# State-space image kernel on eight cores: u turned in pairs of rows and stored as tokens, column chunks fetched by DMA, column sums in y's order, exponents of all chunks in SBUF

**Trace summary.** How to read it: one execution, slowest core, us unless ns; L and a number is a source line. 1 busy time by engine, 2 the same in 40 slices (tenths; PEclk the granted TensorE clock), 3 DMA queues, 4 the chain that set the end, 5 groups by cost and what they waited for, 6 DMA issues and landing times.

```text
span 1337.8 us, 44004 instructions; the slowest of 8 cores (1315.4 to 1337.8 us)
## 1 busy us (share of the span) xinstructions
PE 1224.8 (92%) x19096; PEld 878.6 (66%) x19096; DVE 805.6 (60%) x1392; ACT 645.4 (48%) x1494; POOL 426.3 (32%) x661
## 2 busy tenths in 40 slices
PE   4999999989989988889999999999899999898897
PEld 4887853456558755558997878534555586555587
DVE  4422249958864479965353122499587654799554
ACT  2544314446654457745125443145466544576451
POOL 5000000017666237765000000000166660576640
PEclk9999999989999989999659999999899999899999
DMA  6000000000000010040010000000100000100001
GB/s 112 2 1 1 1 0 1 0 19 11 4 3 2 3 25 4 4 73 2 13 37 1 1 1 2 1 0 0 26 4 4 3 3 2 26 4 4 2 3 48
DMA packets 33310, 15.25 MB, mean 11 GB/s; under 512 B 32288, under 2 KB 32864, under 8 KB 32992
## 3 DMA queue, kind: packets, MB, share of 16 engines
q1 hardware_dynamic: 31776, 12.14, 4.6%
q10 hardware_dynamic: 1344, 0.30, 0.1%
HBM read 6.10 MB, written 3.15 MB: 7 GB/s over the span
## 4 chain that ended last, share of the span: by engine, by line
PE 80%; DVE 11%; issue 4%; ACT 2%; DMA 1%; ACTq 1%; DVEq 0%; PEldq 0%
PE bank L982 9%; PE bank L710 7%; PE bank L698 7%; PE bank L925 7%; PE bank L890 6%; PE bank L869 5%; PE bank L911 5%; PE bank L965 5%; PE bank L758 4%; DVE arena L1486 4%; PE bank L787 4%; PE bank L1004 4%; PE bank L720 2%; PE bank L546 2%; PE bank L814 2%
## 5 line engine op out<-in xcount | busy, mean ns | idle before, releaser
L1309 POOL TENSOR_TENSOR arena<-arena 128x96 f32<-128x96 f32 x256 | 127.4, 516 | 362.7 <-ACTq L351 362.7
L390 POOL TENSOR_TENSOR arena<-arena 128x384 f32<-128x384 f32 x128 | 145.2, 1134 | 111.2 <-ACT arena L1212 96.4
L1608 DVE TENSOR_TENSOR r<-a,tri 128x768 f16<-128x768 f16 x256 | 166.0, 649 | 1.1 <-PE bank L890 0.9
L1309 POOL TENSOR_TENSOR arena<-ecum,arena 128x96 f32<-128x96 f32 x256 | 135.3, 560 | 85.5 <-PE bank L965 70.9
L890 PE MATMUL bank<-r,after 128*128 128x384 f16 x512 | 127.2, 329 | 14.2 <-DVE arena L390 10.5
L1128 ACT ACTIVATE arena<-arena 96x256 f32<-96x256 f32 x256 | 136.7, 536 | 0.5
L1080 ACT ACTIVATE arena<-bank,bias 128x384 f32<-128x384 f32 x144 | 83.7, 581 | 102.9 <-PE bank L698 99.4
L1465 DVE COPY arena<-bank 96x384 f32<-96x384 f32 x48 | 39.3, 818 | 152.7 <-PE bank L710 152.5
L1486 DVE SCALAR_TENSOR_TENSOR arena<-arena,wconv 96x1024 f32<-96x1024 f32 x88 | 112.2, 1280 | 23.0 <-ACT arena L1106 20.5
L982 PE MATMUL bank<-arena 32*32 32x128 f32 x3072 | 125.3, 271 | 0.0
L1657 DVE TENSOR_TENSOR arena<-arena,bank 96x512 f32<-96x512 f32 x64 | 63.9, 998 | 98.8 <-PE bank L982 98.6
(11 more groups left out here) (167 smaller groups left out, 2035.4 us busy)
## 6 DMA issues: line engine op xcount, KB each, us to landing
arena<-dec SPq DMA_DIRECT2D x4, 780.0 KB, 7.2
arena<-in_x SPq DMA_DIRECT2D x2, 1536.0 KB, 12.2
out<-arena SPq DMA_DIRECT2D x8, 384.0 KB, 2.9
arena<-in_x SPq DMA_DIRECT2D x2, 768.0 KB, 16.5
cst<-in_consts SPq DMA_DIRECT2D x1, 483.0 KB, 4.4
wbc<-in_wbc SPq DMA_DIRECT2D x1, 192.0 KB, 3.3
arena<-in_W2T ACTq DMA_DIRECT2D x1, 144.0 KB, 4.8
arena<-in_W ACTq DMA_DIRECT2D x1, 144.0 KB, 13.6
```

What stands on the lines that cost most here:

```text
L390: return eng.tensor_tensor(mk[:, c % WRING].rearrange("p (r t) -> p r t", r=R), decays, gm3[:, c, :].unsqueeze(1).broadcast_to((128, R, Q) ...
L1309: return tt(own_rows(c), rc(weight)[:, c, :].rearrange("p (g r) -> p g r", g=HALF).unsqueeze(3).broadcast_to((128, HALF, RH, N)), tok3[:, ...
L1608: v.tensor_tensor(r16[:, c % 2].rearrange("p k (t r) -> p k t r", r=R), a16[:, :, R * c:R * c + R].unsqueeze(2).broadcast_to((128, 2, Q, R ...
```

**Old kernel.**

| | us |
|---|---|
| median of 3 runs (range) | 1327.27 (1325.48 to 1327.67) |
| the profiled execution: own time | 1339.81 |
| its span (slowest core, core 0) | 1337.8 |
| spans of the other cores | 1315.4 to 1324.5 |
| PE busy | 1224.8 (92%) |
| VectorE (DVE) busy | 805.6 (60%) |
| ScalarE (ACT) busy | 645.4 (48%) |
| GpSimd (POOL) busy | 426.3 (32%) |
| chain of waits: transposes of u (line 869) | 5.3% of the span |
| carry adds into y, rows and columns together (line 1657) | 63.9, 998 ns each |
| copy of u by ScalarE (line 1128) | 136.7, 536 ns each |
| transfer of the decays, 780 KB, four times | 7.2 to landing |

**Computes.**

```python
def _cross_scan(x):
    B, H, W, C = x.shape
    x0 = x.reshape(B, H * W, C)                                  # rows
    x1 = jnp.transpose(x, (0, 2, 1, 3)).reshape(B, H * W, C)      # columns
    return jnp.stack([x0, x1, x0[:, ::-1], x1[:, ::-1]], axis=2)

def _selective_scan(us, dts, As, Bs, Cs, Dsr, dtb):
    dt = jax.nn.softplus(dts + dtb)
    decay = jnp.exp(dt * As)
    xu = dt[..., None] * us
    ...
    def step(h, inp):
        dec, xu_t, b_t, c_t = inp
        h = dec[:, :, None, None] * h + xu_t[..., None] * b_t[:, :, None, :]
        y = jnp.einsum('bkdn,bkn->bkd', h, c_t)
        return (h, y)
    ...
    return ys + us * Dsr

y = _cross_merge(...)       # rows + columns, both directions
y = layer_norm(y) ; return y @ w_out
```

**Change tried.** u is turned once for an image, two rows at a time (128 positions that follow one another), in the row pass. ScalarE copies each turned pair to SBUF; SyncE stores it to DRAM and, with four more transfers, lays its two rows on both halves of the partitions in a ring of four pairs (in the place of the B and C buffer). In the column pass a pair of columns is fetched from DRAM by one transfer, sent to both halves. VectorE scales u from this ring in SBUF. The adds into y of the column pass keep y's order on the y side and permute the PSUM side. ScalarE writes the exponents of all chunks to the ring `ee` in SBUF, in the order that the multiplication reads, where before those of VectorE's chunks stayed in PSUM. Two warm-up matmuls stand ahead of the last wait before the projection out.

```diff
--- before.py
+++ after.py
 QUART = L // 4
 BRING = 8
+UPAIRS = 4
+AHEAD = 3
 
...
 
+        utok = nc.dram_tensor("u_tokens", (images, L, DI), F32, kind="Internal").ap()
+
         xT = sb("xT", L)
...
         state_at = at[0]
-        bct = take(2 * 4 * CB * Q).rearrange("p (k g t) -> p k g t", k=2, g=4)
+        bct_flat = take(2 * 4 * CB * Q)
+        bct = bct_flat.rearrange("p (k g t) -> p k g t", k=2, g=4)
+
+
+        ut = bct_flat[:, 0:2 * UPAIRS * DI].rearrange("p (s n) -> p s n", s=UPAIRS)
         st = take(2 * NST)
         wsuf = take(NC * R)
...
 
-        ud = take(4 * HALF * 2 * Q, ring_at0).rearrange("p (s g k t) -> p s g k t", s=4, g=HALF, k=2)
+        utp = take(UPAIRS * DI, ring_at0).rearrange("p (s n) -> p s n", s=UPAIRS)
         up = take(4 * R * DH).rearrange("p (s n) -> p s n", s=4)
         ring_at = at[0]
...
             cs = slice(YB * q, YB * (q + 1))
-            return y4[:, :, cs, :] if o == 0 else y4[:, :, :, cs].rearrange("p g h w -> p g w h")
+            return y4[:, :, cs, :] if o == 0 else y4[:, :, :, cs]
 
         def y_bank(q):
             return bank[6 + q % 2][0:C, :].rearrange("p (g c t) -> p g c t", g=HALF, c=YB)
+
+        def y_sums(o, q):
+
+            return y_bank(q) if o == 0 else y_bank(q).rearrange("p g c t -> p g t c")
+
+        def row_pair_in(img, p):
+
+            return img * (5 * 16 * NP // UPAIRS) + 64 * (p // UPAIRS + 1)
+
+        def column_pair_in(img, p):
+
+            return img * (5 * 16 * NP // UPAIRS) + 64 * NP // UPAIRS + 16 * (p // UPAIRS + 1)
+
+        def pair_stored(img, p):
+
+            return img * (16 * NP // UPAIRS) + 16 * (p // UPAIRS + 1)
 
 
 
...
 
+            def ut_free(img, o, p):
+
+                if p >= UPAIRS:
+                    sp.wait_ge(up_ready, img * (2 * NC) + o * NC + 2 * (p - UPAIRS) + 2)
+
+            def send_row_pair(img, p):
+
+                sp.wait_ge(ut_kept, img * NP + p + 1)
+                sp.dma_start(utok[img, 2 * Q * p:2 * Q * (p + 1), :], utp[:, p % UPAIRS, :]).then_inc(ut_stored[p % UPAIRS], 16)
+                ut_free(img, 0, p)
+                for k in range(2):
+                    for d in range(2):
+                        sp.dma_start(ut[Q * d:Q * d + Q, p % UPAIRS, k * DI:(k + 1) * DI],
+                                     utp[Q * k:Q * k + Q, p % UPAIRS, :]).then_inc(ut_in[p % UPAIRS], 16)
+
+            def fetch_column_pair(img, p):
+
+                if p == 0:
+
+                    sp.wait_ge(g_ready, (img + 1) * (2 * NC // CB))
+                    for k in range(UPAIRS):
+                        sp.wait_ge(ut_stored[k], pair_stored(img, NP - UPAIRS + k))
+                ut_free(img, 1, p)
+                src = utok[img].rearrange("(h w) n -> h w n", h=H)[:, 2 * p:2 * p + 2, :].rearrange("h w n -> h (w n)")
+                sp.dma_start(ut[:, p % UPAIRS, :], src.unsqueeze(0).broadcast_to((2, H, 2 * DI))).then_inc(ut_in[p % UPAIRS], 16)
+
             for img in range(images):
-                for o in range(2):
-                    lay_forward_decays(img * 2 + o)
+                for p in range(AHEAD):
+                    send_row_pair(img, p)
+                lay_forward_decays(img * 2)
+                for p in range(AHEAD, NP):
+                    send_row_pair(img, p)
+                for p in range(UPAIRS):
+                    fetch_column_pair(img, p)
+                lay_forward_decays(img * 2 + 1)
+                for p in range(UPAIRS, NP):
+                    fetch_column_pair(img, p)
                 if img + 1 < images:
 
                     sp.wait_ge(u_free, img + 1)
...
+                    def turn_pair(p):
+
+                        if p >= 2:
+                            pe.wait_ge(ut_kept, img * NP + p - 1)
+                        apart(pe)
+                        for g in range(HALF):
+                            i = nc.tensor.transpose(bank[p % 2][:, g * C:(g + 1) * C],
+                                                    u4[:, g, 2 * p:2 * p + 2, :].rearrange("p a b -> p (a b)"), ident(C))
+                        i.then_inc(ut_ready, 1)
+
                     if o == 0:
                         bc(o, 0)
...
                             cb(o, b)
+                        for p in range(2):
+                            turn_pair(p)
                         sums()
+                        turn_pair(2)
+                        pe.wait_ge(ut_kept, img * NP + 2)
                     else:
                         for b in range(NEXTBC, NEXTBC + 2):
...
                         sums()
-                    warm(1, 0)
+                    warm(1, 1)
                     ph.end()
 
 
-                    def turn_u(c):
-
-                        pe.wait_ge(uc_ready, n0 + (c + 1))
-                        reuse(pe, up_ready, n0, c, 2)
-                        apart(pe)
-                        for g in range(HALF):
-                            i = nc.tensor.transpose(bank[c % 2][:, g * C:(g + 1) * C],
-                                                    ud[0:C, c % 4, g].rearrange("p k t -> p (k t)"), ident(C))
-                        i.then_inc(ut_ready, 1)
-
-                    for c in range(2):
-                        turn_u(c)
-
                     def turn_u_later(c):
-                        if c >= 2:
-                            turn_u(c)
+                        p, k = divmod(c, 2)
+                        if o == 0 and k == 0 and p + AHEAD < NP:
+                            turn_pair(p + AHEAD)
 
                     def log_decay(c):
 
                         pe.wait_ge(r_ready, n0 + (c + 1))
                         if c >= 2:
-                            if on_pool(o, c - 2):
-                                pe.wait_ge(e_ready, n0 + (c - 1))
-                            else:
-                                weighed(pe, img, o, c - 2)
+                            pe.wait_ge(e_ready, n0 + (c - 1))
 
                         for k, part in enumerate((r16[:, c % 2, 0, :], r16[:, c % 2, 1, :])):
...
                     ph.meet(wait=o == 0)
 
+                pe.wait_ge(ch_ready, (img + 1) * 2 * NP)
+                warm(2, 0)
                 pe.wait_ge(carry_added, (img + 1) * 2 * NQ)
-                pe.wait_ge(ch_ready, (img + 1) * 2 * NP)
 
 
...
 
-                    def copy_u_twice(c):
-                        reuse(act, ut_ready, n0, c, 4)
-                        ac(ud[0:C, c % 4], chunk(u4, o, c).unsqueeze(2).broadcast_to((C, HALF, 2, Q)),
-                           ACT.Copy).then_inc(uc_ready, 1)
+                    def keep_pair(p):
+
+                        act.wait_ge(ut_ready, img * NP + p + 1)
+                        if p >= UPAIRS:
+                            act.wait_ge(ut_stored[p % UPAIRS], pair_stored(img, p - UPAIRS))
+                            act.wait_ge(ut_in[p % UPAIRS], row_pair_in(img, p - UPAIRS))
+                        ac(utp[:, p % UPAIRS, :], bank[p % 2][:, 0:DI], ACT.Copy).then_inc(ut_kept, 1)
 
                     def move_bc(o, b, ring=4, bk=None):
                         n = o * (NC // CB) + b
...
                     softplus_exp()
                     softplus_ln()
+                    if o == 0:
+                        for p in range(2):
+                            keep_pair(p)
                     decays_of_sums()
-                    for c in range(2):
-                        copy_u_twice(c)
+                    if o == 0:
+                        keep_pair(2)
                     ph.end()
 
-                    def copy_u_later(c):
-                        if c >= 2:
-                            copy_u_twice(c)
+                    def keep_pair_later(c):
+                        p, k = divmod(c, 2)
+                        if o == 0 and k == 0 and p + AHEAD < NP:
+                            keep_pair(p + AHEAD)
 
 
...
                         d = bank[2 + c % 2][:, 0:R * Q]
-                        if on_pool(o, c):
-                            if c >= WRING:
-                                weighed(act, img, o, c - WRING)
-                            ac(ee[:, c % WRING, :].rearrange("p (r t) -> p r t", r=R), d.rearrange("p (t r) -> p r t", r=R), ACT.Exp).then_inc(e_ready, 1)
-                        else:
-                            ac(d, d, ACT.Exp).then_inc(e_ready, 1)
+                        if c >= WRING:
+                            weighed(act, img, o, c - WRING)
+                        ac(ee[:, c % WRING, :].rearrange("p (r t) -> p r t", r=R), d.rearrange("p (t r) -> p r t", r=R), ACT.Exp).then_inc(e_ready, 1)
 
                     def keep_inner(c):
 
                         q, k = divmod(c, YB)
                         if o == 0 and k == YB - 1:
                             act.wait_ge(inner_ready, n0 + (c + 1))
-                            ac(y_chunks(o, q), y_bank(q), ACT.Copy).then_inc(inner_kept, 1)
-
-                    skewed([(2, copy_u_later), (0, decay), (-3, state_in), (-5, keep_inner)])
```

(23 more changed lines are left out.)

**Forecast.** PE was taken to bound the row and carry loops, VectorE the column loops. Savings of 2 x (10 + 8) = 36 us, less about 1 us for late first pairs, gave 1292 us, range 1268 to 1316.

**Effect.** The edit cost 8.1% of the run time.

The kernel after takes 1434.7 us (median of 4; three of them 1433.24 to 1435.57) against 1326.66 us before: a ratio of 1.0806, 95% interval 1.0787 to 1.0825. It is 108 us slower, where 35 us faster was forecast. (In a few executions of this and later kernels one die ran at a lower granted clock than the other; they are left out of every comparison, which leaves one execution of the third experiment and two of the sixth.)

What follows compares the result with a forecast made beforehand.

Steps and rivals of the forecast that it cites:

- the saved transposes: Chunk loops: two PE transposes of 274 ns a chunk removed, 0.28 us a chunk; row loops keep half, column loops nothing.
- In the column loops VectorE sets the end.: Column loops: VectorE bounds them; a chunk goes from 1.49 to about 1.36 us, 8 us a loop.
- the strongest way to the other side: Row loops: five DMAs a pair on one queue take 3.2 us; loops about 112 us, kernel about 1347; slower had chance 0.12.
- Its reads moved from PSUM to SBUF may give a little more, and GpSimd may take some back.: Column loops: VectorE's reads from SBUF may gain a little, GpSimd on the same SBUF may take some back; no size given.
- A row chunk goes to about 1.27 us, PE still the limit.: Row loops: a chunk falls from 1.43 to about 1.27 us, VectorE just under PE; 10 us a loop.
- half of 0.28 us a chunk: Row loops: the share they keep of the 0.28 us a chunk that the chain of waits gives the removed transposes.
- The shorter add: Column loops: VectorE's add in y's own order costs near 0.7 us instead of 1.30, 0.15 us a chunk less.
- VectorE's sum of 1.57 us a chunk: Column loops before: VectorE asks for about 0.61 + 0.36 + 0.55/2 us and a quarter of a 1.30 us add.
- The carry loops: Carry loops: bound by PE, they gain nothing.
- The column forecast of 1.36 us a chunk: Column loops: a chunk goes from 1.49 to about 1.36 us with VectorE setting the end, 8 us a loop.

Runs made afterwards that it cites:

- the third experiment: Changed kernel with two fetches a column pair, two straight copies a row pair, and exponents of VectorE's chunks back in PSUM: 1340.9 us, against 1341.26 without that last edit.
- the sixth: Kernel before with only the column pass's adds into y, and the carry loops' adds likewise, in y's own order: 1316.13 and 1317.09 us, 0.994 of it.

**Why the prediction was wrong.**

**The main cause.** The change made the chunk loops wait for transfers. With the fetch of a column pair as two transfers instead of one the kernel went from 1434.7 to 1379.35 us. With a row pair's four copies also issued as two (which moves the same bytes but lays the rows wrongly, so it only times the issues) it went on to 1341.26 us: 93 of the 108 us. In that kernel VectorE was busy 75 of 75 us in both kinds of loop, with its instructions lengthened by GpSimd's, and this took what the saved transposes should have given: it stayed 14 us above the kernel before, and with GpSimd's two operations cut to two elements it took 1306.85 us, 20 us below it.

**The step that failed first: "In the column loops VectorE sets the end."** The prediction took VectorE's time there, 1.36 us a chunk, and gave the fetch of a pair no time at all. The fetch is one transfer whose outermost dimension is the two copies. It moved at 53 GB/s with 13.3% of the DMA engines' time, two packets in flight almost all of the time, and that is one pair every 4.0 us, where two chunks took 3 us before; with three others ahead of it a fetch came 12 to 13 us after its issue. Each column loop grew by 33 us. Split by halves of the partitions the same bytes landed in 2.6 us. The Trainium skill, "DMA: Bandwidth & Descriptors", Rules for kernel authors, says that an outermost dimension smaller than 16, such as a broadcast of c copies, confines the transfer to at most c engines. The trace agrees with two: two or three packets in flight, and two packets of 4 bytes for each fetch where a transfer of 64 rows has 16.

**The price that was known and judged unlikely.** The prediction named five transfers a pair from one queue as the strongest way to the other side, at 3.2 us a pair. An issue took 0.59 us, five 2.97 us, and with the waits between them a pair took 3.7 us (117.2 us / 63 x 2); each row loop grew by 25 to 27 us, where 10 were named. The trace of before had no chain of issues to price it from, but five issues in 2.5 us needed 0.5 us each, and that deserved more than a chance of 0.12. When three issues carried the same bytes, the loop fell from 117 to 96 us and the rate rose from 82 to 105 GB/s, while a copy still took 2.0 us to land (1.9 before), so neither the bytes nor the short runs set it.

**"Its reads moved from PSUM to SBUF may give a little more, and GpSimd may take some back."** The first half gave nothing: with GpSimd's operations cut to two elements VectorE's multiplication of decays takes 549 ns out of SBUF, and it took 546 out of PSUM. The second half was far larger than "some". Beside GpSimd, in the changed kernel and its variants, VectorE's spreading, scaling and multiplication with both inputs in SBUF took 655 to 907, 395 to 585 and 576 to 901 ns in the mean, and 550, 361 and 549 with GpSimd's operations cut; the kernel was then 34 us shorter, part of which is GpSimd's own work left out. Putting the exponents of all chunks in SBUF, alone on the kernel before, cost 1.4% and made the column loops 8 to 11 us longer. An instruction with one input in PSUM kept its 342 to 356 ns beside the same GpSimd. By the Trainium skill, "SBUF — State Buffer", Who interferes with whom, a VectorE instruction with two SBUF inputs contends with a GpSimd instruction that reads SBUF, and one with at most one SBUF input, outside the two-port modes, does not; the trace agrees on both. The spreading lengthened most (641 to 907 ns), though its operands were not touched: in that loop half of the spreadings ran beside GpSimd's multiplication and took 1136 to 1351 ns, and the others took 537 to 543. GpSimd's multiplications stood beside spreading for 75% of their time there, and for 39% in the kernel before, where 44% was beside instructions that read PSUM.

**"A row chunk goes to about 1.27 us, PE still the limit."** With both kinds of transfer changed the row loops took 1.52 us a chunk, with VectorE full; and with GpSimd's operations cut too still 1.45, with no engine full. Taking a quarter of PE's work out of a loop of engines that wait for one another did not shorten it in proportion, although PE had been the fullest. ScalarE waited there 26.6 of 65 us for the transposes that remain, ahead of its next exponents; whether that wait or another sets the loop was not tried. (The saving was also put a little high: half of 0.28 us a chunk leaves 1.29 us.)

**The shorter add, counted in full.** The prediction gave the add in y's own order 0.15 us a chunk, 10 us a column loop, because VectorE was as full there as PE. The add itself came out as forecast: 672 to 678 ns, forecast near 0.7. But alone on the kernel before it made a column loop 2 to 4 us shorter and the kernel some 8 us, because PE had 78% of that loop's chain of waits and VectorE 11%. VectorE's sum of 1.57 us a chunk was also too high for a chunk that took 1.49: the records of its instructions overlap by up to 0.1 us, and it was busy 65 of 70 us.

**What held, and what is luck.** The carry loops did not move, 44.1 us in both kernels. The column forecast of 1.36 us a chunk (87 us a loop) is close to the 85.5 us that the loop takes with both transfers changed and GpSimd's operations cut, but it is not borne out by that: the forecast was for VectorE beside GpSimd, and in that run PE had 60% of the chain of waits and VectorE 22%.

**What to carry to other kernels.**

When work moves from an engine to the DMA queues, put the transfers into the sum like any engine: issues a period times the time of an issue (0.59 us here, for 48 and for 96 KB), and the way a transfer's outermost dimension is cut, since a broadcast written outermost gave a pair every 4.0 us where two plain transfers landed in 2.6 and left nothing in flight half of the time. Before an operand moves from PSUM to SBUF, look whether GpSimd works in SBUF in the same stretch: with both inputs in SBUF VectorE's instructions became 5 to 65% longer in the mean, and when VectorE is near full that is the loop's time. Look also at what the move puts beside GpSimd in time, as the instruction that suffers may be one that was not touched. Of a change with several parts, try each alone: here the order of an add gained some 8 us, the exponents in SBUF cost some 19, and what turning u in pairs gives alone was not tried.

**What the runs showed of the hardware.**

- SyncE's queue took 0.59 us for the issue of a transfer of 48 KB with 64 rows, back to back, and about the same for one of 96 KB (0.596 median).
- One fetch of 192 KB with its two copies outermost: 53 GB/s, 13.3% of the DMA engines' time, two packets in flight 87% of the time and three 12%, two 4-byte packets a fetch; one every 4.0 us with four under way. As two fetches of 96 KB: 2.6 us to landing, 16 4-byte packets each.
- VectorE, both inputs in SBUF, beside GpSimd against GpSimd with operations of two elements (row loop): 828 and 556 ns (128x768 f16), 901 and 552 ns (128x384 f32), 435 and 360 ns (128x192 f32). With one input in PSUM 342 to 356 ns (128x192 f32) beside GpSimd.
- The same 128x768 f16 instruction, one by one: 537 to 543 ns with no GpSimd instruction beside it, 1136 to 1351 ns beside a GpSimd multiplication of 128x384 f32 (1080 ns in the mean).
- An add of 96x512 f32 from PSUM into SBUF took 1304 ns with the 64-element step on the SBUF side and 672 ns with it on the PSUM side.
- In the column loop of the changed kernel (19 matmuls started a microsecond) the granted clock was 0.68, 55 of 85 us at 1.2 GHz and the rest at 2.4 GHz, and the median exponent matmul took 501 ns; with the fetch as two transfers (24 a microsecond), in the same loop, it was 1.00 (2.4 GHz) and 331 ns.
